# Two operations brought forward on each of three engines of a pipelined attention step

### What is the reference?

```
h = layernorm(x)                                   # 8 x 512 x 128, f32
q, k, v = h @ w_q, h @ w_k, h @ w_v                # 16 heads of 64
scores = q @ k.T / 8 + mask                        # own segment of 64, or a distance that 4 divides, up to 256
out = softmax(scores) @ v @ w_o
x = x + layernorm(out)
x = x + layernorm(x @ (W + up_aux @ lora_up @ lora_down @ down_aux).T + b)
```

### What was edited?

On TensorE the last part of the scores (`scores_end`) always follows the middle part, and the projection of head 0, which stood between the first and the middle part of the scores, and that of head 1, which stood in front of the last part, both come behind. On VectorE `shifts` comes in front of `add_even` (the update of att). On ScalarE p_hi comes in front of the y_sb copies and y_hi. On GpSimd p_lo comes in front of y_lo.

```diff
 # GpSimd
+                p = Pos(i, s, LAG_SHIFT + 1)
+                if p.valid(TOTAL):
+                    wait_step(pool, p_hi_ready, p, 1, 1)
+                    wait_step(pool, z_done, p, 1, -3)
+                    pool.tensor_tensor(p_lo[p.s % 4][:], p32[p.s % 2][:], p_hi[p.s % 4][:], ALU.subtract).then_inc(p_ready, 1)
                 p = Pos(i, s, LAG_Y)
...
-                p = Pos(i, s, LAG_SHIFT + 1)
...
 # TensorE
-                elif py.valid(TOTAL):
-                    bank_free(py, prev, 0)
-                    project(py, 0)
                 if ps.valid(TOTAL):
                     scores_middle(ps)
-                    if new or tail:
-                        scores_end(ps)
+                    scores_end(ps)
                 if tail:
...
+                if py.valid(TOTAL) and not (new or tail):
+                    bank_free(py, prev, 0)
+                    project(py, 0)
                 if py.valid(TOTAL):
                     bank_free(py, prev, 1)
                     project(py, 1)
-                if ps.valid(TOTAL) and not (new or tail):
-                    scores_end(ps)
...
 # ScalarE
+                if ph.valid(TOTAL):
+                    wait_step(act, exp_ready, ph, 1, 1)
+                    wait_step(act, z_done, ph, 1, -3)
+                    act.activation(p_hi[ph.s % 4][:], p32[ph.s % 2][:], ACT.Copy).then_inc(p_hi_ready, 1)
                 if py.valid(TOTAL):
                     for n in range(HG):
...
-                if ph.valid(TOTAL):
...
 # VectorE
                     maxima(ps)
+                    shifts(ps)
                 if pv.valid(TOTAL):
                     add_even(pv)
-                if ps.valid(TOTAL):
-                    shifts(ps)
```

More of the change, by code:

```diff
@@ L694, in step @@
                     act.activation(y_hi[py.s % 4][:].rearrange("d h p r x -> d (h p r x)"), y_sb[py.s % 2][:].rearrange("d h n -> d (h n)"), ACT.Copy).then_inc(y_hi_ready, 1)
-                if ph.valid(TOTAL):
-                    wait_step(act, exp_ready, ph, 1, 1)
-                    wait_step(act, z_done, ph, 1, -3)
-                    act.activation(p_hi[ph.s % 4][:], p32[ph.s % 2][:], ACT.Copy).then_inc(p_hi_ready, 1)
                 if pv.valid(TOTAL):
```

### What does the profiler show before the change?

One profiled execution on the slowest core, in us unless ns is written; L12 is line 12 of the kernel. 1 busy time (PEld: TensorE's weight loads), 2 busy tenths in 40 slices (PEclk: granted clock), 3 DMA queues, 4 the chain that ended last, 5 costly groups with the idle time before them and its releaser, 6 DMA issues.

```text
span 695.7 us, 21519 instructions
## 1 busy us (share of the span) xinstructions
PE 616.3 (89%) x8677; PEld 452.3 (65%) x8677; DVE 567.8 (82%) x1531; ACT 477.2 (69%) x740; POOL 503.2 (72%) x297
## 2 busy tenths in 40 slices
PE   3775999999999989998999999998999899997731
PEld 1743667777677767776777767776777677776631
DVE  1537797799989998999989998999899998899343
ACT  1044678887778877887788787887788678886520
POOL 2023677888788787887888878878788788886352
PEclk9759999999999999999999999999999999999785
DMA  5000000001001000100001100100010000000000
GB/s 159 1 0 17 2 17 3 2 18 32 3 2 33 24 11 3 32 18 17 2 2 34 32 4 2 33 21 14 2 33 18 17 3 2 18 17 3 2 31 15
DMA packets 14199, 12.14 MB, mean 17 GB/s; under 512 B 2223, under 2 KB 11668, under 8 KB 14100
## 3 DMA queue, kind: packets, MB, share of 16 engines
q1 hardware_dynamic: 13632, 10.62, 5.0%
q10 hardware_dynamic: 468, 0.15, 0.1%
HBM read 6.44 MB, written 2.10 MB: 12 GB/s over the span
## 4 chain that ended last, share of the span: by engine, by line
PE 51%; DVE 29%; issue 8%; ACT 8%; POOL 2%; DMA 1%; ACTq 0%; POOLq 0%; DVEq 0%
PE work L524 11%; PE score L455 7%; DVE blk_max L802 6%; DVE turned L797 6%; PE work L499 6%; PE score L462 5%; PE work L449 4%; PE work L515 4%; PE score L472 3%; PE work L451 3%; PE work L450 3%; DVE quad_max L810 2%; ACT p_hi L699 2%; DVE att L789 2%; PE work L573 2%
## 5 line engine op out<-in xcount | busy, mean ns | idle before, releaser
L398 POOL TENSOR_TENSOR p_lo<-p,p_hi 128x1536 f16<-128x1536 f32 x64 | 198.8, 3106 | 0.9 <-ACT p_hi L699 0.9
L391 POOL TENSOR_TENSOR y_lo<-y_sb,y_hi 128x1024 f16<-128x1024 f32 x64 | 136.6, 2135 | 60.8 <-ACT y_hi L694 60.7
L690 ACT ACTIVATE y_sb<-work 128x512 f32<-128x512 f32 x128 | 76.4, 597 | 91.6 <-PE work L451 88.3
L797 DVE STREAM_TRANSPOSE turned<-score 128x1536 f32<-128x1536 f32 x64 | 113.3, 1770 | 27.4 <-PE score L462 27.4
L524 PE MATMUL work<-vo,z_sb 128*128 128x128 f32 x1024 | 131.3, 281 | 3.5 <-ACT z_sb L705 3.5
L524 PEld LDWEIGHTS work<-vo,z_sb 128*128 128x128 f32 x1024 | 119.1, 191 | 10.6 <-ACT z_sb L705 5.6
L802 DVE TENSOR_REDUCE blk_max<-turned 128x48 f32<-128x1536 f32 x64 | 112.2, 1753 | 2.2
L404 POOL TENSOR_TENSOR att_odd<-att_odd,u_sb 128x512 f32<-128x512 f32 x56 | 81.6, 1457 | 29.8 <-ACT u_sb L720 29.7
L710 ACT ACTIVATE p<-score,g_max 128x1536 f32<-128x1536 f32 x64 | 98.6, 1541 | 2.5 <-PE score L462 2.4
L720 ACT ACTIVATE u_sb<-work,rden 128x128 f32<-128x128 f32 x224 | 63.8, 368 | 49.7 <-DVE rden L785 49.7
L699 ACT ACTIVATE p_hi<-p 128x1536 f16<-128x1536 f32 x64 | 94.0, 1468 | 0.0
(11 more groups left out here) (138 smaller groups left out, 1111.4 us busy)
## 6 DMA issues: line engine op xcount, KB each, us to landing
x_in<-_attn_hidden_states_dram SPq DMA_DIRECT2D x8, 256.0 KB, 3.0
xn<-xn SPq DMA_DIRECT2D x32, 64.0 KB, 2.3
x_res<-_attn_hidden_states_dram SPq DMA_DIRECT2D x8, 256.0 KB, 2.6
out_dram<-x_out SPq DMA_DIRECT2D x8, 256.0 KB, 2.1
y_lo<-shift SPq DMA_DIRECT2D x64, 2.0 KB
wq_sb<-in_L_attn_w_q_dram SPq DMA_DIRECT2D x1, 512.0 KB, 4.8
wk_sb<-in_L_attn_w_k_dram SPq DMA_DIRECT2D x1, 512.0 KB, 5.8
wv_sb<-in_L_attn_w_v_dram SPq DMA_DIRECT2D x1, 512.0 KB, 7.2
```

Source lines behind the costliest of these rows:

```text
L391: pool.tensor_tensor(y_lo[p.s % 4][:].rearrange("d h p r x -> d (h p r x)"), y_sb[p.s % 2][:].rearrange("d h n -> d (h n)"), y_hi[p.s % 4] ...
L398: pool.tensor_tensor(p_lo[p.s % 4][:], p32[p.s % 2][:], p_hi[p.s % 4][:], ALU.subtract).then_inc(p_ready, 1)
L690: act.activation(y_sb[py.s % 2][:, h, :], work[h][:], ACT.Copy).then_inc(y_copied, 1)
L797: dve.transpose(turned[:], score[p.s % 2][:]).then_inc(turned_ready, 1)
```

### How fast was the old version?

| | before |
|---|---|
| time, median of 3 (lowest to highest) | 696.86 us (696.86 to 697.78) |
| the profiled execution: its own time | 697.42 us |
| its span in the profile | 695.7 us |
| PE busy (matmul) | 616.3 us, 89% |
| DVE busy | 567.8 us, 82% |
| POOL busy | 503.2 us, 72% |
| ACT busy | 477.2 us, 69% |
| mean granted TensorE clock, share of full | 0.954 |

### What did the forecast say?

The prediction took TensorE to bound the ordinary steps, with the gain from earlier scores lost on ScalarE. Its terms summed to 14 + 8 - 4 - 3 = +15 us, 712 us, range 700 to 722.

### What happened to the run time?

The kernel now needs 4.9% more time.

| | before | after |
|---|---|---|
| time, median (lowest to highest) | 697.0 us (695.2 to 699.1) | 731.3 us (730.3 to 732.6) |
| ratio to before, 95% interval | | 1.0491 [1.0468, 1.0514] |
| span of the profiled execution | 695.7 us | 730.7 us |
| PE busy | 616.3 us, 89% | 610.3 us, 84% |
| DVE busy | 567.8 us, 82% | 602.4 us, 82% |

The account below looks back on a forecast made before the run.

Parts of the forecast that it names:

- TensorE bounds the ordinary steps.: Ordinary steps, six of eight per sequence: TensorE runs almost without a gap, 89% busy over the span, and sets their length.
- The scores come earlier, a real gain.: With all scores in front on TensorE, VectorE gets them some 1.5 us earlier; gain expected to be lost on ScalarE.
- p_hi in front of y_sb costs 0.3 us in each ordinary step, 14 us.: ScalarE: p_hi delays y_sb, so attention matmuls start 3.8 us after the scores, not 3.50; 48 x 0.3 = 14 us.
- behind that point nothing gets shorter: Ordinary steps: after the start of the attention matmuls no time is won back, so the 0.3 us stays.
- New and tail steps give back 4 + 3 = 7 us.: p_hi fills ScalarE's idle time, no longer delaying z_sb, 4 us; projections' waits for att go, about 3 us.
- The shifts in front of att cost about 1 us in one step of each sequence, 8 us.: VectorE, where it carries layer norms too: shifts, 1.34 us, come ahead of rden; u_sb, p_hi, y_sb start later; 8 us.
- the forecast's rival of 690 us: VectorE serves att and rden sooner, u_sb starts at the step's begin, new and tail waits go: 690 us; faster 0.10.

### Why the prediction missed: the shift operation is held by GpSimd

The forecast was slower, 712 us in a range of 700 to 722; measured were 731.3 us. The direction was right, the size and the main reason were not.

The main cause is the hold: shift, a VectorE operation of 0.28 us, stands still until a GpSimd operation, mostly y_lo, ends, and is counted as busy meanwhile. About 31 of the 34 us go back to it: with GpSimd's y_lo cut to a sixteenth and every order as in the changed kernel, shift fell from 72.7 us in all to 24.3 and the kernel from 731.3 to 700.5 us, and in the changed kernel no engine had waited for y_lo's result. In the changed kernel 52 of 64 shift operations end 0.14 to 0.15 us behind the GpSimd operation in which they began. They are held because the shifts now run earlier in the step, before the attention update. In the kernel before, 52 of 64 began 0.04 to 0.05 us ahead of GpSimd's att_odd, nearly all of them in the gap before it; now 45 begin inside y_lo and are held. GpSimd's own new order is not needed for a hold: with ScalarE's and GpSimd's order put back (p_hi and p_lo behind y_hi and y_lo again) 53 were held in p_lo, which is longer. And rden and att, which release ScalarE and TensorE, come behind the shifts, so a hold delays them too. Not every hold costs its whole length: with y_lo cut, shift got 48 us shorter in all and the kernel 31. The step behind the longest shift (2.26 us) took 10.32 us and with y_lo cut 8.89; the hold ahead of the tail step, 0.96 us, cost 0.12.

The Trainium skill, "SBUF — State Buffer", section "Who interferes with whom", states that a VectorE instruction with two SBUF inputs contends with a GpSimd instruction that reads SBUF, that the one that comes second is blocked until the other is through, and that tensor_reduce never contends on this chip. The traces agree: shift (two SBUF inputs) went from 0.28 to 1.35 us in the step that lost most and ended 0.15 us behind y_lo, blk_max (tensor_reduce) stayed at 1753 ns, though 60 of its 64 began while GpSimd ran, and att, which reads one of its tensors in PSUM, stayed at 339 ns.

Point by point; a sequence has six ordinary steps and two others, new and tail:

- "TensorE bounds the ordinary steps." That was so before (8.78 to 8.93 us). In the changed kernel it failed: the one ordinary step of each sequence with a short shift ahead of it took 8.89 us, the five others 9.46 to 11.54, and the chain of work that ended last lies on VectorE for 47% of the span and on TensorE for 24%.
- "The scores come earlier, a real gain." True in part. With TensorE's order alone the kernel took 698.6 us, 0.4% more than before. In ordinary steps both y_sb copies then came late and pushed the z_sb copies: 9.00 us instead of 8.78. The gain lies in the new step, 11.3 instead of 11.65.
- "p_hi in front of y_sb costs 0.3 us in each ordinary step, 14 us." The wait was there, but smaller. In the kernel with the attention update again in front of the shifts and the other three parts of the change kept, the attention matmuls mostly started 3.66 us after the scores, instead of 3.50, and the ordinary step grew from 8.78 to 8.88 us: 48 x 0.1 = 5 us. The path was summed from durations, 1.14 us for u_sb and 1.47 for p_hi, where the trace has p_hi 1.01 us behind the start of u_sb and y_sb 1.38 behind that of p_hi, 0.2 us less in all. And "behind that point nothing gets shorter" failed by 0.05 us.
- "New and tail steps give back 4 + 3 = 7 us." About right. In that kernel with one wait more on GpSimd, so that VectorE's hid was no longer held for long, they took 11.08 and 10.44 us instead of 11.65 and 10.88, 1.0 us per sequence and 6 to 7 us in all.
- "The shifts in front of att cost about 1 us in one step of each sequence, 8 us." This is the term that failed most: it measured about 40 us (731.3 us against the 691.3 of the kernel with the attention update in front and the one wait more). The 1.34 us for the shifts was read from a step in which shift began in a gap between two GpSimd operations, and shift took up to 2.26 us where it began inside y_lo; and the delay was put in one step of eight, where it came in most. Without the hold by y_lo, the place of the shifts costs about 9 us (700.5 us with the shifts in front and y_lo cut, 691.3 with the shifts behind, which differ in some other things too), most of it in the step behind the new one (10.45 us instead of 9.07), so for that part alone the forecast was near in size and in place.

The rest of the account, in per cent of before: with VectorE's order put back (the attention update again in front of the shifts) and the long hold on hid removed, the three other parts of the change gave -0.8% (-5.5 us), the place of the shifts +1.2%, the hold by y_lo +4.5%; together +4.9%. Little of the -0.8% comes from the steps in the middle: a full sequence in the middle of the run took 75.1 us instead of 75.4, and in the two profiled executions (spans 687.7 and 695.7 us) 3.9 us of the difference lie behind the start of the last step and 2.9 in front of the second sequence. So 691.3 us is not the forecast's rival of 690 us come true, in which u_sb would have started at once: it started 0.5 us behind the scores, as before.

Putting a part back did not show its price. With VectorE's order put back alone the kernel still took 734.3 us, because the hold moved: GpSimd, whose p_lo no longer waits behind y_hi, ran att_odd, p_lo and y_lo without a gap, and VectorE's hid, a layer-norm scaling of four parts, was held in each of them, 6.9 us instead of 2.15. One wait that let hid go first made it 691.3 us. With ScalarE's and GpSimd's order put back it took 779.6 us, with shift in the longer p_lo, and with the VectorE part alone 836.8 us.

It could have been seen ahead. The trace of before has shifts of different length: 56 are short, and 8 take up to 1.28 us, all of them begun inside p_lo. This one takes 0.96 us, with p_lo running until 303.20 + 3.11 = 306.31, which it outlasts by 0.14 us (VectorE's timeline, then GpSimd's):

```profile
305.49 0.96 DVE L834 TENSOR_TENSOR shift<-neg_maxT 8x128 f16<-8x128 f32 x1
```

```profile
303.20 3.11 POOL L398 TENSOR_TENSOR p_lo<-p,p_hi 128x1536 f16<-128x1536 f32 x1
```

Not settled: how the 9 us for the place of the shifts divide, since no run had the shifts in front, all the work in place and no hold.

### What carries over to other kernels?

When an order moves on VectorE or on GpSimd, lay the two timelines over each other and look at the VectorE operations with two SBUF inputs and at f32 scalings from SBUF to SBUF: if such an operation has a mean well over its shortest, see whether its long ones end just behind a GpSimd operation; then it is waiting, though the profile counts it as busy. Take the price of such an operation from a step in which it begins while GpSimd runs, or find a gap for it; one wait on GpSimd in front of a long operation can be worth more than the order. And when a part is put back and the time doesn't return, compare the durations before giving up the theory: the same loss may have moved to another operation.

### What did the runs show of the hardware?

- A held VectorE operation is shown as busy for the whole time: 1.35 us for 8 x 128 elements whose clear time is 0.28. In the chain of waits such a hold appears as "issue" (1.24 us of the 1.35), and issue rose from 8% to 19% of the span, not all of it from holds (12% with y_lo cut).
- The hold goes instruction by instruction. Of the 6.91 us of hid in the kernel with VectorE's order put back, a row of four parts of 0.33 us each when clear, the first took 1.4 us, the second 3.2 and the third 2.2, each held by one GpSimd operation; the second began at 347.81, 0.04 us after p_lo. An f32 tensor_scalar from SBUF to SBUF is held as well as the tensor_tensor of shift.
- The GpSimd operations that held shift hardly got longer: y_lo took 2135 ns on average before and 2150 after, p_lo 3106 and 3109. But where shift came first, GpSimd lost a little: att_odd took 1.36 us or more in each of the 52 steps of before in which it began 0.04 us behind shift, and 1.26 to 1.28 in the changed kernel, where it never did.
